# Recurrent block-state layer with a feed-forward layer behind it: one wait moved off the sum matmul, side work of all engines placed at other steps

### What does this kernel compute?

```python
def step(S, inp):                              # S: (batch, 4 blocks, 32, 32)
    logits_t, k_t, v_t, beta_t, q_t = inp
    _, idx = jax.lax.top_k(logits_t, TOP_K)    # 2 of 4 blocks
    mask = jnp.zeros_like(logits_t).at[rows, idx].set(1.0)
    sm = jax.nn.softmax(logits_t, axis=-1)
    uw = mask * sm
    uw = uw / (uw.sum(-1, keepdims=True) + 1e-08)
    kn = k_t / (jnp.linalg.norm(k_t, axis=-1, keepdims=True) + 1e-06)
    retrieved = jnp.einsum('bnij,bnj->bni', S, kn)
    delta = v_t - retrieved
    outer = delta[..., :, None] * kn[..., None, :]
    S_upd = jnp.tanh(beta_t[..., None] * S + outer)
    w = uw[..., None, None]
    S_new = (1.0 - w) * S + w * S_upd
    Sq = jnp.einsum('bnij,bj->bni', S_new, q_t)
    block_out = Sq * (Sq * jax.nn.sigmoid(Sq))
    return S_new, jnp.einsum('bn,bnd->bd', sm, block_out)

x = x + layernorm(attn(layernorm(x)))          # attn: projections, scan(step), W_out
x = x + layernorm(ffn(layernorm(x)))           # ffn: silu gate * up, two 512x512 gelu layers, down
```

### Which lines change?

TensorE's sum matmul of half 0 waits only for the outer product; the wait for GpSimd's decayed state is now VectorE's, ahead of that outer product. The write-out of the kept weight 1 - w as an operation of its own (`kept`) is gone: `weights` writes w into two columns with one operation, and ScalarE's staging of the transposed weights turns every second one into 1 - w with a bias and a scale per partition, which VectorE sets up once at the start. The side work is placed anew: matmuls of the gates are split between places 15 and 0, the sums for the readout begin at place 2, the projection of the output ends at place 15, the norms, the router chain and the key norms move to other places, and the store and load of the keys move to another point of the DMA queue. The two halves stay at 4 rows each (`ROWS = (4, 4)`); the lines that only rename this are left out below.

```diff
--- before.py
+++ after.py
...
@@ -389,8 +393,6 @@
                             (w_out[:, :, :], W_out_rows.rearrange("r (c d) -> r c d", c=NI), w_out_loaded),
                             (w2[:, :], w2T, w2_loaded)):
                         sync.dma_start(dst, src).then_inc(loaded, 16)
-                if k >= -1 and real(k + 1):
-                    load_kn(k + 1)
                 if real(k + 4):
                     load_x(k + 4)
                 if real(k + 1):
@@ -398,6 +400,8 @@
                     store_vb(k + 1)
                     load_vb(k + 1)
                     store_r(k + 1)
+                    store_kn(k + 1)
+                    load_kn(k + 1)
                 if real(k - 1):
                     spread_bo(k - 1)
                 if real(k + 1):
@@ -406,8 +410,6 @@
                     store_q(k + 2)
                 if real(k - 4):
                     store_out(k - 4)
-                if real(k + 2):
-                    store_kn(k + 2)
             sync.wait_ge(out_stored, 16 * NC)
 
         @block.gpsimd
...
@@ -514,35 +516,33 @@
                     pool.wait_ge(h1_in_scaled, m + 1)
                     nc.gpsimd.tensor_tensor(h1[:, m, cols], h1[:, m, cols], sh1[:, cols], ALU.mult).then_inc(h1_scaled, 1)
 
-            SCALE_AT = ((0, 7), (0, 8), (0, 9), (0, 11), (0, 13), (0, 15), (1, 0), (1, 1), (1, 3), (1, 4), (1, 5), (1, 7),
-                        (1, 8), (1, 9), (1, 11), (1, 13), (2, 0), (2, 3), (2, 4), (2, 7))
+            SCALE_AT = ((0, 5), (0, 7), (0, 8), (0, 9), (0, 10), (0, 11), (0, 12), (0, 13), (1, 0), (1, 3), (1, 5), (1, 7),
+                        (1, 8), (1, 9), (1, 10), (1, 11), (1, 12), (1, 13), (2, 3), (2, 5))
 
             def pool_between(p, k):
                 if real(k - 2):
-                    if p == 1:
+                    if p == 0:
+                        inv_sqrt(NORM_Y, k - 2)
+                    if p == 2:
                         residual(k - 2)
-                    if p == 5:
+                    if p == 8:
                         inv_sqrt(NORM_X1, k - 2)
-                if real(k + 3) and p == 2:
+                if real(k + 3) and p == 1:
                     inv_sqrt(NORM_IN, k + 3)
-                if real(k - 3) and p in (3, 4):
-                    up_product(p - 3, k - 3)
-                if real(k + 1) and p == 6:
-                    refill(k + 1)
-                if real(k + 2):
-                    if p == 10:
-                        key_norms(0, k + 2)
-                    if p == 12:
-                        key_norms(1, k + 2)
-                    if p == 14:
-                        keys_normalized(k + 2)
+                if real(k - 3) and p in (3, 5):
+                    up_product((p - 3) // 2, k - 3)
+                if real(k + 1):
+                    if p == 4:
+                        keys_normalized(k + 1)
+                    if p == 6:
+                        refill(k + 1)
+                if real(k + 2) and p in (14, 15):
+                    key_norms(p - 14, k + 2)
                 if real(k - 4):
                     if p == 11:
                         inv_sqrt(NORM_O, k - 4)
                     if p == 13:
                         result(k - 4)
-                if real(k - 1) and p == 15:
-                    inv_sqrt(NORM_Y, k - 1)
                 if (k, p) in SCALE_AT:
                     scale_weights(SCALE_AT.index((k, p)))
 
@@ -640,7 +640,11 @@
                 act.wait_ge(r_psum, c + 1)
                 if c:
                     act.wait_ge(r_stored, 16 * c)
-                nc.scalar.activation(r_st[:, :], psR, ACT.Copy).then_inc(r_staged, 1)
+                else:
+                    act.wait_ge(kept_rows_set, 2)
+
+                nc.scalar.activation(r_st[:, :], psR, ACT.Identity, bias=r_bias[:, 0:1], scale=r_scale[:, 0:1]
+                                     ).then_inc(r_staged, 1)
 
             def sq_tanh_of(c):
                 act.wait_ge(sq_psum, c + 1)
@@ -680,15 +684,8 @@
                         stage_beta(k + 1)
                     if p == 15:
                         bank_kn(k + 1)
-                if real(k - 2):
+                if real(k - 3):
                     if p == 1:
-                        norm_apply(NORM_Y, yn[:, :], psY, yn_ready, k - 2)
-                    if p == 7:
-                        norm_apply(NORM_X1, x1n[:, :], x1[:, (k - 2) % X1R], x1n_ready, k - 2)
-                    if p == 13:
-                        copy_x1nT(k - 2)
-                if real(k - 3):
-                    if p == 2:
                         gate(k - 3)
                     if p == 3:
                         copy_up(k - 3)
@@ -696,6 +693,8 @@
                         gelu(g1, h1_psum, g1_ready, k - 3)
                     if p == 14:
                         gelu(g2, h2_psum, g2_ready, k - 3)
+                if real(k - 2) and p == 2:
+                    norm_apply(NORM_Y, yn[:, :], psY, yn_ready, k - 2)
                 if real(k + 3) and p == 5:
                     norm_apply(NORM_IN, xn[:, :], x_in[:, (k + 3) % XR], xn_ready, k + 3)
                 if real(k + 2):
@@ -709,16 +708,21 @@
                     if p == 10:
                         stage_v(k + 2)
                         tanh_beta(k + 2)
-                    if p == 13:
+                    if p == 12:
                         router_tanh(k + 2)
                 if real(k + 1) and p == 4:
                     stage_r(k + 1)
                 if real(k - 1) and p == 8:
                     sq_tanh_of(k - 1)
-                if real(k - 4) and p == 12:
+                if real(k - 4) and p == 13:
                     norm_apply(NORM_O, on[:, :], psO, on_ready, k - 4)
-                if (k, p) in ((1, 2), (1, 3), (1, 11), (1, 14)):
-                    scale_h1((2, 3, 11, 14).index(p))
+                if real(k - 2):
+                    if p == 12:
+                        norm_apply(NORM_X1, x1n[:, :], x1[:, (k - 2) % X1R], x1n_ready, k - 2)
+                    if p == 13:
+                        copy_x1nT(k - 2)
+                if (k, p) in ((1, 1), (1, 3), (1, 7), (1, 11)):
+                    scale_h1((1, 3, 7, 11).index(p))
 
             act.wait_ge(consts_set, 3)
             nc.scalar.activation(warm[:, :], halves[:, 0:1], ACT.Gelu)
...
@@ -758,10 +762,12 @@
             def outer_product(h, g):
                 c, s = divmod(g, CH)
                 dve.wait_ge(delta_ready[h], g + 1)
-                if g == 0 and h == 0:
-                    dve.wait_ge(bank_opened, 1)
-                nc.vector.tensor_tensor(outer[h], delta[:, HALF[h]].unsqueeze(2).to_broadcast([P, HI, N]),
-                                        kn_bank[c % 2][:, s].unsqueeze(1).to_broadcast([P, HI, N]), ALU.mult
+                if h == 0:
+                    dve.wait_ge(bS_ready[0], g + 1)
+                    if g == 0:
+                        dve.wait_ge(bank_opened, 1)
+                nc.vector.tensor_tensor(outer[h], delta[:, HALF[h]].unsqueeze(2).to_broadcast([P, ROWS[h], N]),
+                                        kn_bank[c % 2][:, s].unsqueeze(1).to_broadcast([P, ROWS[h], N]), ALU.mult
                                         ).then_inc(outer_ready[h], 1)
 
             def add_decayed(g):
@@ -919,42 +925,34 @@
 
             def weights(c):
                 dve.wait_ge(urec_ready, c + 1)
-                nc.vector.tensor_scalar(r_tok[:, :, 0], uw[:, :], lsrec[:, 0:1], urec[:, 0:1], ALU.mult, ALU.mult
-                                        ).then_inc(w_ready, 1)
-
-            def kept(c):
-                dve.wait_ge(w_ready, c + 1)
-                nc.vector.tensor_scalar(r_tok[:, :, 1], r_tok[:, :, 0], -1.0, 1.0, ALU.mult, ALU.add
-                                        ).then_inc(r_tok_ready, 1)
+                dve.wait_ge(soft_ready, c + 1)
+                nc.vector.tensor_scalar(r_tok[:, :, 0:2], uw[:, :].unsqueeze(2).to_broadcast([P, NB, 2]), lsrec[:, 0:1],
+                                        urec[:, 0:1], ALU.mult, ALU.mult).then_inc(r_tok_ready, 1)
 
             def dve_between(p, slot, k):
                 at = (p, slot)
                 if real(k - 1):
                     c = k - 1
-                    if at == (8, 2):
+                    if at == (9, 0):
                         readout(0, c)
-                    if at == (9, 0):
+                    if at == (10, 0):
                         readout(1, c)
-                    if at == (15, 1):
-                        norm_stats(NORM_Y, psY, y_psum, c + 1)
-                    if at == (15, 2):
-                        norm_aggr(NORM_Y, c)
                 if real(k - 2):
                     c = k - 2
-                    if at == (0, 2):
+                    if at == (0, 0):
+                        norm_stats(NORM_Y, psY, y_psum, c + 1)
+                    if at == (0, 1):
+                        norm_aggr(NORM_Y, c)
+                    if at == (1, 2):
                         norm_shift(NORM_Y, c)
-                    if at == (4, 0):
```

(111 more changed lines are left out.)

### What does the profiler show before the change?

The page is one execution under the profiler, slowest core; times in us unless marked ns, Lnnn a source line. Parts: engine busy times, 40 slices in busy tenths (PEclk is TensorE's granted clock), DMA queues, the critical chain, the costliest instruction groups (busy, mean ns, idle before and its releaser), DMA issues.

```text
span 1399.1 us, 28626 instructions
## 1 busy us (share of the span) xinstructions
PE 963.1 (69%) x6786; PEld 868.2 (62%) x6786; DVE 1261.0 (90%) x5859; ACT 848.9 (61%) x2728; POOL 1007.6 (72%) x2108
## 2 busy tenths in 40 slices
PE   2356576767777677776767777776777766776686
PEld 1245466666666676666666666666666666666686
DVE  3899899999999999999999999999999999999941
ACT  2465566666666666666666666666666666665531
POOL 2687677777777777777777777777777777777642
PEclk9997699999999999999999999999999999999998
DMA  2411110111111011111101111110111111011000
GB/s 61 133 29 30 30 27 12 29 33 30 32 33 29 12 29 33 30 33 33 29 12 29 33 30 33 32 29 12 31 31 30 32 33 29 13 26 29 3 8 7
DMA packets 163127, 41.53 MB, mean 30 GB/s; under 512 B 135312, under 2 KB 152976, under 8 KB 162960
## 3 DMA queue, kind: packets, MB, share of 16 engines
q1 hardware_dynamic: 162960, 39.71, 13.0%
HBM read 28.46 MB, written 9.11 MB: 27 GB/s over the span
## 4 chain that ended last, share of the span: by engine, by line
DVE 60%; PE 18%; issue 12%; ACT 8%; POOL 1%; DMA 1%; SPq 1%; POOLq 0%; DVEq 0%
DVE S L781 15%; DVE Pk L749 12%; PE PS L1058 12%; DVE delta L755 10%; DVE PS L763 10%; DVE PS L771 6%; ACT PS L576 6%; PE PS L1091 3%; PE PS L1097 1%; DVE r_tok L927 1%; ACT on L586 1%; DVE gate_t L815 1%; DVE shift L809 1%; DMA vb_scratch<-vb_st 1%; PE PS L1105 1%
## 5 line engine op out<-in xcount | busy, mean ns | idle before, releaser
L445 POOL TENSOR_TENSOR bS<-S,vb_ring 128x128 f32<-128x128 f32 x1024 | 416.3, 407 | 310.7 <-DVE S L781 300.8
L1058 PE MATMUL PS<-bS,ident 128*128 128x128 f32 x1024 | 254.9, 334 | 409.3 <-DVE PS L763 405.3
L576 ACT ACTIVATE PS<-PS 128x128 f32<-128x128 f32 x1024 | 268.4, 262 | 380.4 <-PE PS L1058 273.8
L1058 PEld LDWEIGHTS PS<-bS,ident 128*128 128x128 f32 x1024 | 170.3, 209 | 489.8 <-POOL bS L445 447.0
L571 ACT ACTIVATE G<-S,r_ring 128x128 f32<-128x128 f32 x1024 | 406.3, 397 | 76.7 <-DVE S L781 18.2
L781 DVE SCALAR_TENSOR_TENSOR S<-PS,r_ring,G 128x128 f32<-128x128 f32 x1024 | 354.7, 346 | 48.3 <-ACT PS L576 41.9
L436 POOL TENSOR_TENSOR Pq<-S,q_ring 128x256 f32<-128x256 f32 x512 | 376.5, 735 | 0.3 <-DVE S L781 0.3
L763 DVE TENSOR_TENSOR PS<-delta,PS 128x128 f32<-128x128 f32 x1024 | 296.2, 289 | 3.2
L749 DVE TENSOR_TENSOR Pk<-S,PS 128x128 f32<-128x128 f32 x1024 | 288.9, 282 | 8.2
L755 DVE TENSOR_REDUCE delta<-Pk 128x4 f32<-128x132 f32 x1024 | 289.0, 282 | 4.3
L1067 PE MATMUL PS<-Pq,ident 128*128 128x128 f32 x2048 | 279.0, 285 | 1.0 <-POOL Pq L436 1.0
(11 more groups left out here) (96 smaller groups left out, 1093.7 us busy)
## 6 DMA issues: line engine op xcount, KB each, us to landing
kn_ring<-kn_scratch SPq DMA_DIRECT2D x32, 256.0 KB, 3.0
q_ring<-q_scratch SPq DMA_DIRECT2D x32, 256.0 KB
vb_scratch<-vb_st SPq DMA_DIRECT2D x32, 128.0 KB, 5.0
vb_ring<-vb_scratch SPq DMA_DIRECT2D x32, 128.0 KB, 2.1
bo_own<-bo SPq DMA_DIRECT2D x256, 8.0 KB, 1.9
x_in<-x_dram SPq DMA_DIRECT2D x32, 64.0 KB
kn_scratch<-kn_st SPq DMA_DIRECT2D x128, 16.0 KB
out_dram<-o_st SPq DMA_DIRECT2D x32, 64.0 KB
```

The costliest lines, as they stand in the source:

```text
L445: nc.gpsimd.tensor_tensor(bS[:, HALF[h]], S[:, (g - 1) % SR, HALF[h]], vb_ring[:, c % 2, 1, HALF[h], s].unsqueeze(2).to_broadcast([P, HI, N]),
L576: nc.scalar.activation(U[h], pre[h], ACT.Tanh).then_inc(U_ready[h], 1)
L1058: nc.tensor.matmul(tile_of(A, 0), ident[:, :], bS[:, HALF[0]].rearrange("p i j -> p (i j)"), start=False, stop=True, skip_group_check=True ...
```

### How fast was the old version?

| | |
|---|---|
| time, median of 3 runs | 1397.05 us (1395.76 to 1397.87) |
| profiled execution, own time | 1400.91 us |
| its span in the profile | 1399.1 us |
| mean granted TensorE clock | 0.934 |
| busy: VectorE / GpSimd / TensorE / ScalarE | 90% / 72% / 69% / 61% |
| chain that ended last, by engine | VectorE 60%, TensorE 18%, issue 12%, ScalarE 8% |
| weights' last operation (`kept`), starts between 535.4 and 739.5 us | 6, so 40.82 us a turn |
| start of half 0's product at place 12 | 599.78, 640.97, 681.22 us (turns of 41.19 and 40.25 us) |
| granted clock in the first of these turns, 610.28 to 612.85 and 612.85 to 615.42 us | 0.52 and 0.50 |
| granted clock in the second, 641.12 to 682.24 us | 1.00 throughout |
| places without side work on VectorE, or with three small operations | 2.41 us each |
| copies of the readout at the tail | readout ends 1353.23, projection starts 1360.06 us |

### What happened to the run time?

Faster: a run takes 3.3% less time than it did.

The changed kernel takes 1350.28 us (median of 4 runs, 1349.36 to 1352.8) beside 1396.4 us of the kernel before in the same session: a ratio of 0.9673, 95% interval 0.9655 to 0.969, or 46 us less. Predicted were 1340 us (1318 to 1368).

The account below looks back on a forecast made before the run. The prediction took a 2.41 us loop, not VectorE's throughput, to bound each place. From 1397 us it took 23 (wait), 13 (norm), 11 (0.71 us operation) and 13 (clock), added 3 (start): about 1340 us, range 1318 to 1368.

Parts of the forecast that it names:

- A place is bounded by a loop, and not by VectorE's throughput: Outer product of half 0 through sum matmul, tanh and blend to the next outer product sets a place: 2.41 us.
- The second wait costs 0.045 us a step, 23 us; on VectorE it is free: Sum matmul with one wait instead of two starts earlier, about 0.045 us in each of 512 steps: 23 us.
- The layernorm apply in place 12 waits for a shift ahead of the tanh; moved, 13 us: Apply before the tanh waits 0.49 us in 28 turns; moved to place 13 it no longer blocks: 13 us.
- Of the 0.71 us operation's 0.62 us, 0.35 us a turn are gained, 11 us, as the fused weights fill place 2 or 3: Place 2 loses its 0.71 us operation; 0.35 of 0.62 us kept in 32 turns: 11 us.
- Filling place 15 and thinning places 0 and 1 saves most of the clock drop, 13 us: Place 15 had no side matmul and the clock halved behind it in some turns; the new placement saves 13 us.
- Moving small operations is free until a place is overfull: Places with no side work and with three small operations both take 2.41 us, so moving such operations costs nothing.
- 3 us more at the start: Keys' store and load stand ahead of the gates' load in the starting queue, and the readout runs later: 3 us lost.
- The strongest way to slower: Later readout holds TensorE's sum matmul about 1.5 us in 31 turns, VectorE's wait costs 0.05 us: about 1412 us; slower 0.06.
- the clock term: Fourth term: filling place 15 and thinning places 0 and 1 saves most of the drop to half clock, 13 us.

### Why was the prediction right, and which of its steps missed?

The main cause: TensorE's sum matmul (the matmul that adds the decayed state of half 0 to the outer product) stands on a loop (outer product, sum matmul, tanh, blend, product, delta, next outer product) that sets the length of most of the 512 steps (a place is one of the 16 steps of a turn). Its second semaphore wait delayed its start by 0.08 us and the blend by 0.06 us in most of them. Moving that one wait to VectorE, with all else as before, took the kernel from 1395.34 to 1369.31 us; putting it back into the changed kernel took that from 1350.28 to 1380.67 us. So 26 to 30 of the 46 us are this wait. Three gains were measured one by one on the kernel before: 26.0 us for the wait, 16.1 us for the output norm's apply moved from place 12 to 13, 20.2 us for the deleted operation that wrote 1 - w, 62 us in all. The change as a whole got 46, as its placement only moved the fall of TensorE's clock to other places and put side work on the loop; each of these two was worth 13 to 14 us when undone alone.

- **A place is bounded by a loop, and not by VectorE's throughput.** Right. VectorE is busy 90% of the span, yet its 92% in the changed kernel go with places of 2.35 instead of 2.41 us: the matmul's start 0.08 us earlier shortened outer product to blend from 1.23 to 1.17 us.
- **The second wait costs 0.045 us a step, 23 us; on VectorE it is free.** The mechanism was right; that 23 us came so near 26 us is partly luck, as two errors cancel. The cost of a step was too small: the matmul's start came 0.08 us earlier, and a matmul with one wait starts 0.05 to 0.06 us behind its releaser, not the 0.10 us taken from the tail (those two rows gave 0.04 us, not 0.045). And it was counted in all 512 steps, where 9 of the 16 places got shorter by 0.06 to 0.08 us: 20 us of the 26 us. The other 6 us lie in places 0 and 1, where the clock fell in fewer turns. Nothing was lost on VectorE: with the wait there, the places without large side work are shorter by the full 0.06 us.
- **The layernorm apply in place 12 waits for a shift ahead of the tanh; moved, 13 us.** Right. Moved alone it made place 12 0.45 us shorter in 28 turns, 12.6 us; the kernel gained 16.1 us, and in its trace fewer turns had slow clocks in places 0 and 1.
- **Of the 0.71 us operation's 0.62 us, 0.35 us a turn are gained, 11 us, as the fused weights fill place 2 or 3.** The operation did lengthen place 2, and the size was too small: without it alone the kernel gained 20.2 us (place 2 from 3.04 to 2.44 us). The two-column operation took 0.28 us, as long as the one-column one. Why the operation was so long, the prediction didn't ask; the last section has rows that point to a wait for GpSimd.
- **Filling place 15 and thinning places 0 and 1 saves most of the clock drop, 13 us.** This step failed. Place 15 got work, but in the turn looked at TensorE then was busy only 0.97 us in 2.45 us of places 0 and 1, and in place 1 or 2 of every turn the granted clock fell to 0.5. The drop moved and did not go: the mean granted clock is 0.924, before 0.934. Place 0 was over 2.5 us in 17 of 27 turns before; now place 2 is over 2.6 us in 27 of 27 turns. Places 0 and 1 did get 0.56 us a turn shorter, but the drop now falls where the readout sums start, so the sum matmul queues behind them at half speed: place 3 rose from 2.50 to 2.86 us, and place 2 takes 2.73 us where it takes 2.42 us at full clock. By these places the drop costs 0.62 us a turn, about as much as the 0.57 us a turn (40.82 less 40.25 us) that it cost before. With six idle matmuls added to places 0 and 1, nothing else changed, the clock held in most turns, places 2 and 3 fell to 2.42 and 2.55 us, and the kernel took 1336.0 us, 14 us less, 11 of them in the steps.
- **Moving small operations is free until a place is overfull.** True of small ones (0.14 to 0.21 us), and this hid a term that the sum lacks. A side operation of 0.28 us in slot 0 of VectorE, between delta and outer product of half 0, lies on the loop and costs 0.06 to 0.07 us; in slot 2, between product and delta of half 1, it is free. The changed kernel has operations of 0.28 us and more in slot 0 of eleven places, the kernel before in five. With six of them in slot 2, places 4 to 10 got 0.40 us a turn shorter and the kernel took 1337.16 us, 13 us less.
- **3 us more at the start.** Wrong in sign and small: the first of the per-place additions of half 1 starts at 28.39 us instead of 32.60. The stretch behind the last grew from 56.3 to 59.2 us, with the clock: it was 56.1 us in all three variants of the changed kernel.
- **The strongest way to slower: the later readout holds TensorE at place 13.** It didn't: place 13 takes 2.41 us and place 14 2.34 us.

The forecast came 10 us too low: the clock term's 13 us did not come, nor did slot 0's 13 us stand in the sum, while wait, norm and the operation that wrote 1 - w together were worth 62 us where 47 were counted. That these misses nearly cancel is luck, and they don't simply add: each of the three alone also had fewer clock drops in its trace.

On the clock, the rows show granted values of 1.00 and 0.5, that is 2.4 and 1.2 GHz, and a fall behind a stretch in which TensorE was busy 0.97 us of 2.45 us. The Trainium skill, "TensorE: Matmul & The Clock Gate", section "What's actually happening", says that the array's clock passes a gate that is set by how busy the engine has been recently; by that, adding matmuls in places 0 and 1 should hold the clock, and the trace agrees: 1.00 through places 1 to 4 of a turn with six matmuls more, 0.51 and 0.50 from the end of place 1 on without.

### What carries over to other kernels?

Find the loop that sets a step before counting busy shares: an operation is free or not by where it stands in that loop first, and only then by its length. On such a loop count the semaphore waits of each matmul and give those that another engine passes early anyway to that engine. And when matmuls are spread over a step sequence, look at the thinnest stretch and at what runs right behind it: here moving work out of one place thinned the next, and the clock drop cost about 0.6 us a turn in either spot.

### What did the hardware show beyond what was expected?

- A second wait delays this matmul even when the first semaphore has long been passed: its start came 0.14 to 0.15 us after the outer product's end with two waits, 0.05 to 0.06 us with one. The blend behind it came 0.06 us earlier with one (1.17 us after the outer product's start, not 1.23 us), so the wait costs a step 0.06 us. On VectorE a blend with three waits starts 0.03 us behind the tanh.
- The clock drop of the kernel before was on an edge. In the traces with TensorE's work untouched, and only a wait, a norm or a VectorE operation changed, the turns with a place 0 over 2.5 us were 9, 8 and 9 of 27, and 17 in the trace of the kernel before. Each of these parts alone measured 1 to 6 us more than its own places show. But the kernel before varies in this itself, from 1392.3 us at a mean granted clock of 0.955 to 1400.91 us at 0.934, and the three traces have 0.952 to 0.955: how much of it is the edit's and how much the execution's was not found, nor what decides a single turn.
- The operation that wrote 1 - w took 0.70 to 0.71 us in 28 turns, for 4 elements in each partition, and 0.17 to 0.21 us in the first four turns. In the 28 turns the gate product stands ahead of it, so that it starts 0.06 us behind the start of GpSimd's product of state and query, and it ends 0.02 to 0.03 us behind that product's end. In the first four no such product is running when it starts, and it is short. One turn of each kind in the kernel before, GpSimd and VectorE:

```profile
617.68 0.74 POOL L436 TENSOR_TENSOR Pq<-S,q_ring 128x256 f32<-128x256 f32 x1
...
617.74 0.71 DVE L927 TENSOR_SCALAR r_tok<-r_tok 128x4 f32<-128x4 f32 x1
```

```profile
83.74 0.74 POOL L436 TENSOR_TENSOR Pq<-S,q_ring 128x256 f32<-128x256 f32 x1
...
83.60 0.21 DVE L927 TENSOR_SCALAR r_tok<-r_tok 128x4 f32<-128x4 f32 x1
```

So some 0.5 us of it look like a wait for GpSimd, which no run moved away: whether the operation a little earlier in its place would have cost as little as its removal was not tried.
